# A first expert stage with W1 stationary, and a second with two accumulators

### What does this kernel compute?

```python
h = tok(x, W, b, alpha)                                   # (16, 250, 256)
h = h + attn0(layernorm(h))                               # 16 heads, causal
# layer 0 feed-forward, E = 8
xf = layernorm(h).reshape(-1, 256)
idx = argmax(softmax(xf @ Wg + bg))
y = gelu(xf @ W1[e] + b1[e]) @ W2[e] + b2[e]              # exact gelu, e = idx of the token
h = h + y
h = h + attn1(layernorm(h))                               # decayed retrieval
# layer 1 feed-forward, E = 32, K = 4, I = 128, capacity 256
x = layernorm(h).reshape(-1, 256)
topk_w, topk_idx = top_k(softmax(x @ gate_w.T), 4)        # weights normalised to sum 1
buf[e, slot] = x[token]                                   # first 256 rows of each expert
g, u = split(buf[e] @ w_gate_up[e])
out[token] += (silu(g) * u) @ w_down[e] * gate            # summed over the token's experts
out += shared expert + h
```

### What was edited?

In the first expert stage a tile's product with W1 has the weights stationary and the tokens moving, so that its result is already transposed; the bias, now one number per partition, goes into ScalarE's gelu, which writes the operand of the second product. GpSimd copies the tile's W1 from the resident weights into a ring of three, ahead of TensorE. The result banks in PSUM come in pairs, and the loops are unrolled by six tiles. The zero fills are issued before the tiles, ahead of the routing's own transfers on that queue, and nine more fills clear a second accumulator `acc`.

In the last stage even experts add into `out` and odd ones into `acc`; the wait of an expert's adds is for the expert two before, and the weighted rows have four buffers. After the last expert eight chunks of both accumulators (4,096 rows in all) are loaded, added on VectorE and stored to `out`.

```diff
 stage_ffn0
+            sp.wait_ge(zeroed, 2)
+            for n in range(FILLS):
+                sp.dma_start(xe[bass.ds(n * rows, rows), :]..., zero[:, :]).then_inc(cleared, 16)
+            for n in range(ACCROWS // 512):
+                sp.dma_start(acc[512 * n:512 * n + 512, :].rearrange("(p a) d -> p (a d)", a=4),
+                             zero[:, 0:4 * D]).then_inc(cleared, 16)
...
-                clear(i)
...
-            def up(s, r, e):
-                    mm = pe.matmul(pA[:, 0:D], xgT[:, r, 128 * c:128 * c + 128],
-                                   w1[:, bass.ds(e * (DC * D) + D * c, D)], start=(c == 0), stop=(c == DC - 1))
-            def turn_a(s, r):
-                    mm = pe.transpose(paT[:, 128 * c:128 * c + 128], act1[:, r, 128 * c:128 * c + 128], ident)
+            def up(s, r, par):
+                pe.wait_ge(w1_set, s + 1)
+                for a in range(DC):
+                    for c in range(DC):
+                        mm = pe.matmul(pA[par][:, 128 * a:128 * a + 128],
+                                       w1s[:, r, D * c + 128 * a:D * c + 128 * a + 128],
+                                       xgT[:, r, 128 * c:128 * c + 128], start=(c == 0), stop=(c == DC - 1))
...
-                act.activation(act1[:, r, :], pre[:, r, :], ACT.Gelu).then_inc(a_act, 1)
-                act.copy(aT[:, r, :], paT[:, 0:D]).then_inc(at_out, 1)
+                for a in range(DC):
+                    g1 = act.activation(aT[:, r, 128 * a:128 * a + 128], pA[par][:, 128 * a:128 * a + 128], ACT.Gelu,
+                                        bias=b1[:, bass.ds(e * DC + a, 1)])
...
-                dve.tensor_tensor(pre[:, r, :], pA[:, 0:D], b1[:, bass.ds(e * D, D)], ALU.add).then_inc(a_pre, 1)
+                pool.tensor_copy(w1s[:, r, :], w1[:, bass.ds(e * (DC * D), DC * D)]).then_inc(w1_set, 1)
 stage_ffn1
+            for c in range(CHUNKS):
+                if c >= HELD:
+                    store(c - HELD)
+                    sp.wait_ge(stored, 16 * (c - HELD + 1))
+                sp.dma_start(wide(even, c), chunk(out, c)).then_inc(even_in[c % HELD], 16)
+                sp.dma_start(wide(odd, c), chunk(acc, c)).then_inc(odd_in[c % HELD], 16)
+            for c in range(CHUNKS - HELD, CHUNKS):
+                store(c)
...
+                dve.tensor_tensor(even[:, c % HELD, :], even[:, c % HELD, :], odd[:, c % HELD, :],
+                                  ALU.add).then_inc(joined, 1)
...
+                into = acc if r % 2 else out
                 pool.wait_ge(y_set, e + 1)
-                if r % 2:
-                    pool.wait_ge(added[0], 8 * CT * (e + 1))
-                elif not (isinstance(e, int) and e == 0):
-                    pool.wait_ge(added[1], 8 * CT * e)
+                if r >= 2:
+                    pool.wait_ge(added[r - 2], 16 * CT * (i + 1))
+                elif not (isinstance(i, int) and i == 0):
+                    pool.wait_ge(added[r + 2], 16 * CT * i)
...
-                    pool.indirect_dma_start(out[:, :], ..., yo[:, r % 2, t, :], ...).then_inc(added[r % 2], 16)
+                    pool.indirect_dma_start(into[:, :], ..., yo[:, r, t, :], ...).then_inc(added[r], 16)
```

More of the change, by code:

```diff
@@ L31 @@
 OUTROWS = 1 + B * N + CAP1
+ACCROWS = 4608
+JOINED = 128 * 32
 I1 = 128
@@ L740, in _, with stage_ffn0 @@
                 body(Step(b // 2, b % 2))
-def stage_ffn0(nc, g, w, xs, ys, xe, out):
+def stage_ffn0(nc, g, w, xs, ys, xe, acc, out):
     ctx = ExitStack()
@@ L794, in stage_ffn0 @@
         w2 = sb("b_w2", [128, E0 * DC * D])
-        b1 = sb("b_b1", [128, E0 * D])
+        b1 = sb("b_b1", [128, E0 * DC])
         b2 = sb("b_b2", [128, E0 * D])
@@ L809, in stage_ffn0 @@
         tps, lps, rps = ps("b_tps"), ps("b_lps"), ps("b_rps")
+        FILLS = E1 * CAP1 // (128 * ZROWS)
         block = ctx.enter_context(nc.Block())
@@ L821, in _ @@
                                  src[e].rearrange("(c p) i -> p c i", p=128)).then_inc(w_in, 16)
-            for dst, src in ((b1, w["L0_ffn_b1"]), (b2, w["L0_ffn_b2"])):
-                sp.dma_start(dst[:, :], src.rearrange("(a e) i -> a (e i)", a=1).broadcast_to([128, E0 * D])).then_inc(w_in, 16)
+            with nc.allow_non_contiguous_dma(reason="2048 numbers, once"):
+                sp.dma_start(b1[:, :], w["L0_ffn_b1"].rearrange("e (c p) -> p (e c)", p=128)).then_inc(w_in, 16)
+            sp.dma_start(b2[:, :], w["L0_ffn_b2"].rearrange("(a e) i -> a (e i)", a=1).broadcast_to([128, E0 * D])).then_inc(w_in, 16)
             loads = [(g.wraw[:, n, :, :], w[name].rearrange("(c p) d -> p c d", p=128))
@@ L835, in _ @@
             g.ATTENTION1_IN = 16 * (len(loads) + 1)
+            sp.wait_ge(zeroed, 2)
+            for n in range(FILLS):
+                rows = 128 * ZROWS
+                sp.dma_start(xe[bass.ds(n * rows, rows), :].rearrange("(p a) d -> p (a d)", a=ZROWS),
+                             zero[:, :]).then_inc(cleared, 16)
+            for n in range(ACCROWS // 512):
+                sp.dma_start(acc[512 * n:512 * n + 512, :].rearrange("(p a) d -> p (a d)", a=4),
+                             zero[:, 0:4 * D]).then_inc(cleared, 16)
+            for t in range(CAP1 // 128):
+                sp.dma_start(out[OUTROWS - 128 * (t + 1):OUTROWS - 128 * t, :], zero[:, 0:D]).then_inc(cleared, 16)
         @block.tensor
@@ L1063, in stage_ffn0 @@
         RING = 3
+        ROUND = 2 * RING
         xg = sb("b_xg", [128, RING, D])
         xgT = sb("b_xgT", [128, RING, D])
-        pre = sb("b_pre", [128, RING, D])
-        act1 = sb("b_act", [128, RING, D])
+        w1s = sb("b_w1s", [128, RING, DC * D])
         aT = sb("b_aT", [128, RING, D])
         yo = sb("b_yo", [128, RING, D])
-        pT = [tps, lps]
-        pA, pB = rps, ps("b_pB")
         x_in = [sem(f"b_x_in{i}") for i in range(RING)]
-        xgt_full, xgt_out, a_full, a_pre, a_act, at_full, at_out, y_full, y_set = (sem("b_" + n) for n in (
-            "xgt_full", "xgt_out", "a_full", "a_pre", "a_act", "at_full", "at_out", "y_full", "y_set"))
+        w1_set, xgt_full, xgt_out, a_full, a_set, y_full, y_set = (sem("b_" + n) for n in (
+            "w1_set", "xgt_full", "xgt_out", "a_full", "a_set", "y_full", "y_set"))
         y_out = [sem(f"b_y_out{i}") for i in range(RING)]
-        pxT = ps("b_pxT")
-        paT = ps("b_paT")
+        pX, pA, pB = [ps("b_pxT"), tps], [rps, ps("b_pA")], [ps("b_pB"), lps]
         @block.sync
@@ L1099, in store @@
                 sp.dma_start(ys[bass.ds(s * 128, 128), :], yo[:, r, :]).then_inc(y_out[r], 16)
[L1101 to L1107, removed]
             for s in range(RING):
@@ L1127, in _ @@
                 sp.wait_ge(y_out[r], 16 * (TILES0 // RING))
-            sp.wait_ge(cleared, 16 * (FILLS + CAP1 // 128))
+            sp.wait_ge(cleared, 16 * (FILLS + ACCROWS // 512 + CAP1 // 128))
         @block.tensor
@@ L1134, in _, with turn_x @@
             pe.wait_ge(w_in, W_IN)
-            def turn_x(s, r, i):
+            def turn_x(s, r, par, i):
                 pe.wait_ge(x_in[r], 16 * i + 16)
-                if not (isinstance(s, int) and s == 0):
-                    pe.wait_ge(xgt_out, s)
+                if not (isinstance(s, int) and s < 2):
+                    pe.wait_ge(xgt_out, s - 1)
                 for c in range(DC):
-                    mm = pe.transpose(pxT[:, 128 * c:128 * c + 128], xg[:, r, 128 * c:128 * c + 128], ident)
+                    mm = pe.transpose(pX[par][:, 128 * c:128 * c + 128], xg[:, r, 128 * c:128 * c + 128], ident)
                 mm.then_inc(xgt_full, 1)
@@ L1145, in expert @@
                 return pe.value_load(tab[0:1, bass.ds(s, 1)], min_val=0, max_val=E0 - 1)
-            def up(s, r, e):
+            def up(s, r, par):
+                pe.wait_ge(w1_set, s + 1)
                 pe.wait_ge(xgt_out, s + 1)
-                pe.wait_ge(a_pre, s)
-                for c in range(DC):
-                    mm = pe.matmul(pA[:, 0:D], xgT[:, r, 128 * c:128 * c + 128],
-                                   w1[:, bass.ds(e * (DC * D) + D * c, D)], start=(c == 0), stop=(c == DC - 1))
-                mm.then_inc(a_full, 1)
@@ L1155, in turn_a @@
-            def turn_a(s, r):
-                pe.wait_ge(a_act, s + 1)
-                pe.wait_ge(at_out, s)
-                for c in range(DC):
-                    mm = pe.transpose(paT[:, 128 * c:128 * c + 128], act1[:, r, 128 * c:128 * c + 128], ident)
[L1160 to L1166, removed]
+                if not (isinstance(s, int) and s < 2):
+                    pe.wait_ge(a_set, s - 1)
@@ new lines, in up, with down @@
+                for a in range(DC):
[3 more added lines that the diff above has]
+                                       xgT[:, r, 128 * c:128 * c + 128], start=(c == 0), stop=(c == DC - 1))
+                mm.then_inc(a_full, 1)
+            def down(s, r, par, e):
+                pe.wait_ge(a_set, s + 1)
+                if not (isinstance(s, int) and s < 2):
+                    pe.wait_ge(y_set, s - 1)
```

(168 more changed lines are left out.)

### What did one profiled run look like?

The page is one execution under the profiler, slowest core; times in us unless marked ns, Lnnn a source line. Parts: engine busy times, 40 slices in busy tenths (PEclk is TensorE's granted clock), DMA queues, the critical chain, the costliest instruction groups (busy, mean ns, idle before and its releaser), DMA issues. The chain is left out here.

```text
span 1461.2 us, 26247 instructions
## 1 busy us (share of the span) xinstructions
PE 1161.8 (80%) x7200; PEld 915.4 (63%) x7201; DVE 786.0 (54%) x3499; ACT 657.5 (45%) x1872; POOL 903.5 (62%) x923
## 2 busy tenths in 40 slices
PE   5689999999999999867749967888878596565651
PEld 3367777777777777646636656777767485454440
DVE  2577777777777777637833314666665542222221
ACT  2177777777777777741113324544445211111110
POOL 0498889998999999826710004778877621444444
PEclk9799999999999999995569988999998798888885
DMA  3100000000000000016234441222210025665653
GB/s 126 55 16 15 15 16 14 14 14 14 14 15 19 23 0 1 1 37 222 57 97 157 168 163 38 59 78 77 62 31 8 3 87 171 138 130 124 131 108 37
DMA packets 87669, 93.29 MB, mean 64 GB/s; under 512 B 25755, under 2 KB 77525, under 8 KB 87356
## 3 DMA queue, kind: packets, MB, share of 16 engines
q1 hardware_dynamic: 53820, 67.09, 14.2%
q0 software_dynamic: 33792, 25.52, 9.6%
HBM read 51.96 MB, written 48.65 MB: 69 GB/s over the span
## 5 line engine op out<-in xcount | busy, mean ns | idle before, releaser
L472 ACT ACTIVATE pr<-sm,nmax 125x125 f32<-125x125 f32 (+1 forms) x512 | 224.6, 443 | 3.9 <-DVE nmax L616 3.7
L712 POOL TENSOR_TENSOR pr<-pr,rinv 125x250 f32<-125x250 f32 (+1 forms) x256 | 203.1, 815 | 16.7 <-DVE rinv L623 16.7
L700 POOL TENSOR_TENSOR rot<-rot,cst 128x500 f32<-128x500 f32 x128 | 150.4, 1175 | 71.2 <-DVE rot L634 69.4
L1796 POOL DMA_INDIRECT xe<-c_xr,c_rowi x128 | 154.8, 1210 | 39.0 <-issue 38.0
L616 DVE CUSTOM_DVE_ANT_0 sm<-Sp,cst 125x125 f32<-125x125 f32 (+1 forms) x512 | 150.0, 349 | 46.7 <-issue 46.7
L479 ACT COPY prT<-PT 125x750 f32<-125x750 f32 x128 | 100.7, 787 | 128.7 <-PE PT L340 128.7
L340 PEld LDWEIGHTS PT<-cst,pr 125*125 125x125 f32 x768 | 93.3, 188 | 52.3 <-issue 50.7
L340 PE MATMUL PT<-cst,pr 125*125 125x125 f32 x768 | 116.6, 288 | 9.9 <-POOL pr L712 9.6
L331 PE MATMUL Sp<-kT,qT 64*125 64x125 f32 (+1 forms) x1024 | 117.0, 347 | 0.2 <-DVE nmax L616 0.2
L2041 POOL DMA_INDIRECT out_dram<-d_yo,d_dest x64 | 99.2, 1549 | 27.6 <-issue 27.6
L2004 DVE TENSOR_TENSOR d_yo<-d_pdn,d_gate 128x512 f32<-128x512 f32 x32 | 22.1, 691 | 165.3 <-DMA out_dram<-d_yo,d_dest 165.2
(11 more groups left out here) (286 smaller groups left out, 2788.1 us busy)
## 6 DMA issues: line engine op xcount, KB each, us to landing
xe<-b_zero SPq DMA_DIRECT2D x16, 530.0 KB, 2.8
d_x<-xe SPq DMA_DIRECT2D x32, 265.0 KB, 3.4
d_wgu<-in_L_ffn_w_gate_up_dram SPq DMA_DIRECT2D x32, 256.0 KB, 3.7
xin<-in_x_dram SPq DMA_DIRECT2D x16, 500.0 KB, 3.4
b_xg<-xs SPq DMA_DIRECT2D x39, 128.0 KB, 2.0
ys<-b_yo SPq DMA_DIRECT2D x39, 128.0 KB, 1.7
b_w<-in_L_ffn_W_dram SPq DMA_DIRECT2D x16, 256.0 KB, 5.7
d_wdn<-in_L_ffn_w_down_dram SPq DMA_DIRECT2D x32, 128.0 KB, 4.0
```

The source lines that it names most:

```text
L472: e = act.activation(pr[:, t % 2, hd, c], sm[:, t % 2, hd, c], ACT.Exp, bias=nmax[:, t % 2, it, hd:hd + 1], scale=-1.0, accum_out=sums[:, ...
L700: pool.tensor_tensor(turned, turned, cst[:, C_SIN:C_SIN + N].unsqueeze(1).broadcast_to([128, 2, N]), ALU.mult).then_inc(rot_set, 1)
L712: e = pool.tensor_tensor(part, part, rinv[:, t % 2, :, it:it + 1].broadcast_to([HT, 2, HT * (it + 1)]), ALU.mult)
L1796: pool.indirect_dma_start(xe[:, :], bass.IndirectOffsetOnAxis(ap=rowi[:, par, it, c:c + 1], axis=0), xr[:, par, it, :], None, bounds_check ...
```

### How long did it take before?

| what | value |
|---|---|
| median of 3 runs | 1460.26 us (1459.17 to 1460.59) |
| profiled execution | 1463.06 us, its span 1461.2 us |
| mean granted TensorE clock | 0.885 |
| busy: TensorE, VectorE, ScalarE, GpSimd | 80%, 54%, 45%, 62% of the span |
| mean DMA rate over the span | 64 GB/s |
| first expert stage, starts of the first bias (L1242), four in a row | 789.10, 791.65, 794.20, 797.41 us |
| last stage, VectorE: busy and idle of its lines L1981 to L2004 | about 62 us and 184 us |
| last stage, TensorE: L1909, L1917, L1899 busy | 73.8, 48.5, 26.4 us |

### What was expected?

The prediction took the last stage to be bound by the order of its accumulating scatters. Last stage net of join 33 us saved, first expert stage 6 saved, fills 2 lost: 1460 - 33 - 6 + 2 = 1423 us, range 1385 to 1458.

### Did it help?

New time over old: 0.9526, so faster.

The changed kernel takes 1391.0 us (1386.77 to 1396.89) against 1460.42 us for the kernel before on the same chip; the ratio is 0.9526, with a 95% interval of 0.9492 to 0.9559. That is 69 us, where 37 us had been forecast.

The account below looks back on a forecast made before the run.

Parts of the forecast that it names:

- this mechanism: Last stage: with two accumulators a pair waits only for the pair before last, hiding 2.5 us of landing behind other issues.
- the price of the weight loads: First expert stage: four weight loads per tile become eight, at 0.18 us each; TensorE's work becomes about 2.6 us a tile.
- The last stage's loop: Last stage, 32 experts: two accumulators take the time per expert from 7.7 to 5.1 us, so about 82 us go.
- The old step: Last stage before the change: about 245 us in all, 7.7 us for each of 32 experts.
- The new step: Last stage with two accumulators: GpSimd needs 4.1 us, TensorE 4.65 us; 5.1 us an expert with some collisions.
- The join: End of last stage: 12.6 MB at 280 GB/s, 45 us, plus 4 us to start and drain, hidden by nothing.
- The way to a slower kernel that had been named: Last stage: throughput-limited adds, 6.6 us a step (35 us gained), join 66 us, giving 1490 us; chance of slower overall 0.10.
- The first expert stage: First expert stage: about 2.6 us a tile against a mean period of 2.77 us; 39 tiles give some 6 us.
- the old mean: First expert stage before the change: a mean period of 2.77 us a tile.
- The fills: Routing: 13.2 MB of fills moved under it may hold up scatters and first tile loads, perhaps 2 us lost.

### Why the time fell by more than was forecast

The main cause, shown by a run: in the kernel before, the adds of one expert into the output had to land before those of the next could be issued. With the changed kernel's adds all into one accumulator again, and its four buffers kept, the step per expert went back from 3.96 us to 7.11 us and the time to 1459.65 us (1457.8 us for the kernel before on that chip), though that run has no join at all and keeps the faster first expert stage. With two accumulators but only two buffers the step was 4.43 us and the time 1401.8 us. With two orders of adds in flight the landing of one falls beside the issues of the other.

The forecast (1423 us) had the direction and this mechanism right, and two of its steps wrong: the price of the weight loads and that of the fills. Its terms:

- **The last stage's loop: 82 us forecast, 94.9 us measured.** Two sizes were off. The old step was taken as 7.7 us, from VectorE's busy and idle time in the stage over 32, which takes in the 17 us before the first expert's result and counts overlapping instructions twice; first to last start over 31 gives 7.02 us. The new step was put at 5.1 us, above the 4.65 us that TensorE needed at the clock of that stage before; but that clock was 0.81 on average, with TensorE's products filling 60% of the time, and at 83% it was 1.00. In one expert the three products now take 0.66, 1.89 and 1.03 us, 3.6 us together, so TensorE isn't the limit. The forecast also let the 2.5 us of landing vanish behind the other accumulator's issues. It hasn't vanished: from issue to landing an add takes 5.2 us now, where it took 3.8 us, and the adds of two experts, in one order, take 0.8 us from GpSimd's marker instruction to the first issue, 1.85 us to the second and 5.2 us to its landing. That is 7.85 us, or 3.9 us for each expert (an estimate from the rows of the trace), where a pair of adds came every 4.11 us. GpSimd's own 3.71 us for a pair and transfer engines at a share of 1.01 lie close by; which of the three would give first wasn't tried.
- **The join: 49 us forecast, 46.7 us measured.** The rate was taken from a slice that moved 222 GB/s with the engines six tenths busy, as an estimate of 280 GB/s; it was 270 GB/s. The way to a slower kernel that had been named, adds limited by their own throughput at 6.6 us a step and a join at 190 GB/s, didn't come: a pair of adds took 4.11 us.
- **The first expert stage: 6 us forecast, 27.0 us measured from the table to the last store.** The step that failed was the price of the weight loads. Eight in place of four, at 0.18 us each, were taken to bring TensorE's work to 2.6 us a tile; eight loads took 0.97 us, 0.12 us each, beside the products and not on top of them, and the usual tile took 2.25 us. A 128-column product costs half a 256-column one here (eight took 1.13 us, as four did), so holding W1 stationary costs TensorE nothing (0.96 us for this product in both kernels), and the two transposes of the activations, about 0.3 us of a 2.55 us tile, are simply gone. With single banks in place of the pairs the usual tile stayed at 2.25 us. Besides, the old mean was 2.91 us and not 2.77 us: the mean had been taken from three steps, and the trace of the whole stage shows one step of 9.5 us, where the last tile loads stood in the queue behind the last fills, and ten steps of about 3.2 us at the heads of rounds of three, where there are now five of about 2.7 us. Some 12 of the 27.0 us are owed to the fills' leaving: with them put back among the tiles the stage was 12.3 us longer.
- **The fills: 2 us forecast, 13.8 us measured.** The loss was seen, but its size was a guess. The scatters of the routing land in 8.0 us in place of 3.9 us beside the fills, four buffers of normalised rows don't cover that, and VectorE's wait for the landings rose from 1.3 to 14.5 us. With the fills at 0, 4.7, 8.9 and 13.7 MB (the forecast had 13.2 MB for all of them), the routing took 71.0, 75.8, 79.4 and 84.6 us, about 1 us for each MB. With the 8.9 MB of fills put back among the tiles, the routing was 8.8 us shorter and the tiles were 12.3 us longer, 1393.4 us in all. So the new place of the fills is no part of the gain: it is about even, and the second accumulator's own fills cost some 5 us.

The terms measured, -94.9 and +42.5 (46.7 us of join, less 4.2 us of a shorter end of the loop), -27.0, +13.8 and -0.5, make the -66.1 us between the two traces. Against the forecast the loop gave 12.9 us more, the join cost 6.5 us less and the first stage gave 21.0 us more, while the fills cost 11.8 us more; the errors cancel in part, and 29 us of the difference between these traces were missed. With the first expert stage changed alone the kernel took 1440.7 us against 1457.8 us: a quarter of the gain is there, and the other three quarters, by difference, are in the last stage.

The Trainium skill, "DMA: Bandwidth & Descriptors", section on the anatomy of one DMA, gives about 2.0 us of fixed cost for a GpSimd transfer, mostly the wait for the write's receipt, plus bytes at 436 GB/s; for the 128 KB of one add that is an estimate of 2.3 us. The traces have 3.8 us from issue to landing in the kernel before and 5.2 us in the changed one, so here the measurement decides.

### What carries over to other kernels?

Where accumulating transfers must follow one another because they may hit the same rows, it is their landing and not their issue that sets the pace; a second accumulator pays one landing for two steps in place of one, though each landing may get longer, and its price (clearing it and one pass to join) can be worked out beforehand from bytes and a rate. A busy engine's time per step is only a floor at the clock of that moment: where it waits a lot, read the time of its products at full clock before taking it as the new limit. Fills that nobody waits for still cost: by bytes, beside scatters that somebody waits for, and by their place in the queue, ahead of a load.

### What did the runs show of the hardware?

- For float32, at a granted clock of 1.00, eight 128-column products with eight weight loads took 1.13 us and four 256-column ones 1.13 us as well; the weight loads were hidden in both (0.97 and 0.73 us).
- Beside fills, in slices of the page at 271 and 308 GB/s, indirect scatters of 125 rows took 8.0 us to land in place of 3.9 us.
- With two orders of accumulating scatters in flight they land later (5.2 us in place of 3.8 us), but their number per time still rose from a pair in 7.22 us to a pair in 4.11 us.
- The share of the transfer engines isn't a measure of bytes: with adds and expert loads they moved 223 GB/s at a share of 1.01, and in the join 270 GB/s at 0.79.
- More buffers in front of a strict order only move the wait: VectorE's 165.2 us at its output became 166.9 us at its row numbers.
